# Edge repacking of a graph network kernel: batches of 112 and 96 units in place of 100 and 97

## The edit

The first batch takes 112 units and the second 96, so the tables in memory and the inputs `dst_flat`, `src_flat` and `edge_f` have 208 rows (200 before). The padded rows fill the last unit, so the memset of its tail is gone. The start-up measurements on VectorE now cover the last unit too, with three more small operations. The four loads of a piece, which SyncE's queue issued one behind the other in one group, are issued one in each of four groups, and the masks are made from a piece 12 steps later (16 for the last piece).

```diff
-PACK_LAST = EDGES - (PACKS - 1) * PACK
...
-BATCHES = ((0, 100), (100, PACKS - 100))
+WHOLE_LEAST = len(MOST) + 1
+BATCHES = ((0, 112), (112, 96))
+PACK_ROWS = sum(count for _, count in BATCHES)
...
-PREP_OPS = (33, 34)
+PREP_OPS = (33, 33)
...
-        pack_rel = nc.dram_tensor("pack_rel", [PACK_PAD, STEP], I32).ap()
+        pack_rel = nc.dram_tensor("pack_rel", [PACK_ROWS, STEP], I32).ap()
...
         def piece_made_at(q):
 
-            return (0, PIECE_PACKS * (q + 1) + 20) if q < PIECES_ALL - 1 else (1, 20)
+            return (0, PIECE_PACKS * (q + 1) + 32) if q < PIECES_ALL - 1 else (1, 36)
 
         def piece_loaded_at(q):
 
             l, m = piece_made_at(q)
-            return l, m // GROUP - 2
+            return l, m // GROUP - 2 * BLOCKS
...
-            def piece_load(q):
+            def piece_load(q, part):
 
                 first, end = packs_of(q)
-                sp.wait_ge(packed_whole, 16 * (2 if end <= BATCHES[0][1] else 4))
-                sp.wait_ge(joined, end)
-                if q >= 2:
-                    sp.wait_ge(remasked, q - 1)
-                for b in range(BLOCKS):
-                    half = slice(b * RUN, (b + 1) * RUN)
+                if part == 0:
+                    sp.wait_ge(packed_whole, 16 * (2 if end <= BATCHES[0][1] else 4))
+                    sp.wait_ge(joined, end)
+                    if q >= 2:
+                        sp.wait_ge(remasked, q - 1)
+                b = part % BLOCKS
+                half, here = slice(b * RUN, (b + 1) * RUN), slice(b * RUN * 128, (b + 1) * RUN * 128)
+                if part < BLOCKS:
                     sp.dma_start(idx_all[:, first:end, half].bitcast(I32),
-                                 pack_src[first:end, b * RUN * 128:(b + 1) * RUN * 128].rearrange("u (r g) -> r u g", g=RUN)).then_inc(pack_idx_in, 16)
+                                 pack_src[first:end, here].rearrange("u (r g) -> r u g", g=RUN)).then_inc(pack_idx_in, 16)
+                else:
                     sp.dma_start(pieces_i[q % 2][:, 0:end - first, half],
-                                 pack_rel[first:end, b * RUN * 128:(b + 1) * RUN * 128].rearrange("u (r g) -> r u g", g=RUN)).then_inc(piece_in[q % 2], 16)
+                                 pack_rel[first:end, here].rearrange("u (r g) -> r u g", g=RUN)).then_inc(piece_in[q % 2], 16)
...
                         for q in range(PIECES_ALL):
-                            if piece_loaded_at(q) == (l, g):
-                                piece_load(q)
+                            at_l, at_g = piece_loaded_at(q)
+                            if l == at_l and 0 <= g - at_g < 2 * BLOCKS:
+                                piece_load(q, g - at_g)
...
-            measured_by(nc.vector.tensor_reduce(pair_flags[0:PAIRED, 4:5], measured.rearrange("p j i -> p (j i)"), AX.X, ALU.add))
+            measured_by(nc.vector.tensor_scalar(near[:], row_f[:], PAIRED - 0.5, None, ALU.is_lt))
+            whole_pairs = near[0:PAIRED + 1, :]
+            nc.vector.tensor_tensor(measured[:, 1, :], measured[:, 1, :], whole_pairs.to_broadcast([PAIRED + 1, len(MOST) + len(LEAST)]), ALU.mult)
+            measured_by(nc.vector.tensor_tensor(measured[:, 0, WHOLE_LEAST:WHOLE_LEAST + 1], measured[:, 0, WHOLE_LEAST:WHOLE_LEAST + 1], whole_pairs, ALU.mult))
+            measured_by(nc.vector.tensor_reduce(pair_flags[0:PAIRED + 1, 4:5], measured.rearrange("p j i -> p (j i)"), AX.X, ALU.add))
...
-                    if batch:
-                        squeeze(nc.vector.memset(plane_i[1][count - 1:count, PACK_LAST:], OUTSIDE))
...
-        "edge_f": pad(a["edge_attr_16"], PACK_PAD * PACK).T,
+        "edge_f": pad(a["edge_attr_16"], PACK_ROWS * PACK).T,
```

More of the change, by code:

```diff
@@ L137, in build @@
         rel_tab = nc.dram_tensor("rel_tab", [BLOCKS, STEPS * 128], F32).ap()
-        pack_rel = nc.dram_tensor("pack_rel", [PACK_PAD, STEP], I32).ap()
[L139 to L142, removed]
+        pack_rel = nc.dram_tensor("pack_rel", [PACK_ROWS, STEP], I32).ap()
+        pack_src = nc.dram_tensor("pack_src", [PACK_ROWS, STEP], I32).ap()
+        pack_src_t = nc.dram_tensor("pack_src_t", [PACK_ROWS, STEP], I32).ap()
+        pack_rel_tab = nc.dram_tensor("pack_rel_tab", [BLOCKS, PACK_ROWS * 128], F32).ap()
+        pack_edges = nc.dram_tensor("pack_edges", [PACK_ROWS, 128, 128], F32).ap()
         ident = sb("ident", [128, 128], BF16)
@@ L296, in build @@
         pair_rise = pool_sb[0:PAIRED + 1, STEP:STEP + PACK].bitcast(BF16)
-        measured = run_counts[0:PAIRED, 0:2 * (len(MOST) + len(LEAST))].rearrange("p (j i) -> p j i", j=2)
+        measured = run_counts[0:PAIRED + 1, 0:2 * (len(MOST) + len(LEAST))].rearrange("p (j i) -> p j i", j=2)
         pair_flags = sb("pair_flags", [128, 5])
@@ L1615, in _ @@
                     spot = j * PACK + at
-                    last = nc.vector.tensor_tensor(measured[:, j, i:i + 1], pair_dst[0:PAIRED, spot:spot + 1], pair_dst[0:PAIRED, j * PACK:j * PACK + 1], ALU.subtract)
+                    last = nc.vector.tensor_tensor(measured[:, j, i:i + 1], pair_dst[:, spot:spot + 1], pair_dst[:, j * PACK:j * PACK + 1], ALU.subtract)
             measured_by(last)
@@ L1620, in _ @@
             measured_by(last)
-            measured_by(nc.vector.tensor_reduce(pair_flags[0:PAIRED, 4:5], measured.rearrange("p j i -> p (j i)"), AX.X, ALU.add))
+            measured_by(nc.vector.tensor_scalar(near[:], row_f[:], PAIRED - 0.5, None, ALU.is_lt))
[3 more added lines that the diff above has]
+            measured_by(nc.vector.tensor_reduce(pair_flags[0:PAIRED + 1, 4:5], measured.rearrange("p j i -> p (j i)"), AX.X, ALU.add))
             measured_by(nc.vector.tensor_scalar(far[:], row_f[:], 2.0 * PACK_RATE, -PACK_SLACK, ALU.mult, ALU.add))
             for j in range(2):
-                last = nc.vector.tensor_tensor(measured[:, j, 0:1], pair_dst[0:PAIRED, j * PACK:j * PACK + 1], far[0:PAIRED, :], ALU.subtract)
+                last = nc.vector.tensor_tensor(measured[:, j, 0:1], pair_dst[:, j * PACK:j * PACK + 1], far[0:PAIRED + 1, :], ALU.subtract)
             measured_by(last)
@@ L1631, in _ @@
             for j in range(2):
-                measured_by(nc.vector.tensor_tensor(apart[0:PAIRED], apart[0:PAIRED], measured[:, j, 0:1], ALU.add))
+                measured_by(nc.vector.tensor_tensor(apart[0:PAIRED + 1], apart[0:PAIRED + 1], measured[:, j, 0:1], ALU.add))
             measured_by(nc.vector.tensor_tensor(apart[0:1], apart[0:1], measured[0:1, 0, 1:2], ALU.add))
@@ L2194 @@
         "dst_steps": dst.reshape(STEPS // 2, 2, STEP),
-        "dst_flat": pad(a["dst"], PACK_PAD * PACK + RUN, NODES),
+        "dst_flat": pad(a["dst"], PACK_ROWS * PACK + RUN, NODES),
         "dst_starts": pad(a["dst"], PACK_PAD * PACK, NODES)[::PACK][None],
         "dst_next": pad(a["dst"], padded + RUN, NODES)[after].transpose(2, 0, 1),
-        "src_flat": pad(a["src"], PACK_PAD * PACK),
-        "edge_f": pad(a["edge_attr_16"], PACK_PAD * PACK).T,
+        "src_flat": pad(a["src"], PACK_ROWS * PACK),
+        "edge_f": pad(a["edge_attr_16"], PACK_ROWS * PACK).T,
         "edge_m": edge_m.reshape(GROUPS, GROUP, BLOCKS, 128, RUN, EDGE_DIM).transpose(0, 3, 1, 2, 5, 4).reshape(GROUPS, 128, GROUP * BLOCKS * EDGE_DIM * RUN),
```

## The program it belongs to

```python
# 12,500 nodes, 64 features; 212,500 edges sorted by dst (200,000 random ones and a self loop for each node)
def ref(node_features, edge_index, edge_features, enc_W, enc_b, msg_W1, msg_b1, msg_W2, msg_b2, gru_..., ro_...):
    src, dst = (edge_index[0], edge_index[1])
    h = node_features @ enc_W + enc_b
    for l in range(3):
        cat = concatenate([h[src], h[dst], edge_features], axis=-1)          # 64 + 64 + 16
        m = relu(cat @ msg_W1[l] + msg_b1[l]) @ msg_W2[l] + msg_b2[l]
        agg = segment_sum(m, dst, num_segments=n_nodes)
        h = gru_cell(agg, h, gru_Wih[l], gru_Whh[l], gru_bih[l], gru_bhh[l])
    return relu(h @ ro_W1 + ro_b1) @ ro_W2 + ro_b2
x = layernorm(x + ref(x, ...), axis=-1)
```

## Where the time went without the edit

| | before |
|---|---|
| time, median (lowest to highest) of 3 runs | 6450.19 us (6450.04 to 6456.7) |
| profiled execution: its time, its span | 6460.33 us, 6458.6 us |
| GpSimd busy | 4582.0 us (71%) |
| VectorE busy | 3995.7 us (62%) |
| TensorE matmul busy | 3000.9 us (46%) |
| ScalarE busy | 350.3 us (5%) |
| chain that ended last | GpSimd 46%, issue 19%, SyncE's queue 18%, VectorE 8%, DMA 6%, TensorE 3% |

### Profiler output for the unedited kernel

How to read it: one execution, slowest core, us unless ns; L and a number is a source line. 1 busy time by engine, 2 the same in 40 slices (tenths; PEclk the granted TensorE clock), 3 DMA queues, 4 the chain that set the end, 5 groups by cost and what they waited for, 6 DMA issues and landing times.

```text
span 6458.6 us, 73312 instructions
## 1 busy us (share of the span) xinstructions
PE 3000.9 (46%) x8058; PEld 1656.1 (26%) x8058; DVE 3995.7 (62%) x5440; ACT 350.3 (5%) x542; POOL 4582.0 (71%) x4701
## 2 busy tenths in 40 slices
PE   5555555423333345544444444444644444444444
PEld 4222222211121123322222222222322222222222
DVE  5888887755555556555555555555665555555555
ACT  1000000000000000000000000000000000000001
POOL 7777777765454465777777777777777777777776
PEclk6666666655555566665566566656666666666566
DMA  5233332222122221222222222222222222222221
GB/s 141 53 76 74 75 76 66 55 55 45 50 50 48 52 61 43 48 48 48 47 50 47 47 49 47 47 47 48 49 47 50 48 48 47 47 48 47 47 50 35
DMA packets 518884, 347.93 MB, mean 54 GB/s; under 512 B 247275, under 2 KB 410445, under 8 KB 517909
## 3 DMA queue, kind: packets, MB, share of 16 engines
q0 software_dynamic: 150080, 154.46, 12.6%
q1 hardware_dynamic: 292752, 155.24, 9.4%
q10 hardware_dynamic: 75536, 33.46, 2.1%
HBM read 304.24 MB, written 38.36 MB: 53 GB/s over the span
## 4 chain that ended last, share of the span: by engine, by line
POOL 46%; issue 19%; SPq 18%; DVE 8%; DMA 6%; PE 3%; DVEq 0%; ACT 0%; ACTq 0%; POOLq 0%
POOL p_src L1068 46%; SPq L626 8%; DMA pool_sb<-in_edge_f 3%; SPq L622 2%; SPq L854 2%; SPq L809 1%; DVE pool_sb L1844 1%; DMA state<-state 1%; DVE work_ps L1945 1%; DVE folds L1980 1%; SPq L877 1%; DMA p_src<-p_tab 1%; SPq L868 1%; DVE p_src L1942 1%; SPq L813 1%
## 5 line engine op out<-in xcount | busy, mean ns | idle before, releaser
L1068 POOL DMA_INDIRECT p_src<-p_tab,idx_all x4603 | 4488.9, 975 | 1766.6 <-issue 1399.4
L1942 DVE TENSOR_TENSOR p_src<-work_ps,p_src 128x512 f32<-128x512 f32 x602 | 415.7, 691 | 1723.7 <-DMA p_src<-p_tab,idx_all 1415.6
L1238 PE MATMUL bank<-hot,folds 128*128 128x96 f32 x2408 | 621.0, 405 | 1619.4 <-DVE folds L1980 1613.6
L1219 PE MATMUL work_ps<-w_edges,msg 128*128 128x512 f32 x1204 | 1057.3, 977 | 25.7 <-DMA windows_sb<-q_tab 25.7
L1238 PEld LDWEIGHTS bank<-hot,folds 128*128 128x128 f32 x2408 | 500.0, 288 | 1889.3 <-DVE folds L1980 1830.5
L1975 DVE SCALAR_TENSOR_TENSOR work_ps<-work_ps,rel 128x1024 f32<-128x1024 f32 x602 | 741.5, 1232 | 20.8
L1945 DVE TENSOR_TENSOR work_ps<-p_src,bank 128x1024 f32<-128x1024 f32 x602 | 739.8, 1229 | 20.5
L1980 DVE TENSOR_REDUCE folds<-work_ps 128x256 f32<-128x1024 f32 x602 | 730.2, 1213 | 0.0
L1232 PE MATMUL bank<-hot,enc_w 128*16 128x96 f32 x832 | 150.8, 326 | 1058.8 <-DVE folds L1980 1058.8
L1294 PE MATMUL bank<-state,gate_w 128*128 128x468 f32 x324 | 254.2, 882 | 639.7 <-DVE chunk_sum L2000 336.2
L1844 DVE COPY_PREDICATED pool_sb<-dst_i,pool_sb 100x1095 f32<-100x1095 uint8 (+21 forms) x264 | 303.9, 1151 | 196.9 <-DMA pool_sb<-in_edge_f 185.1
(11 more groups left out here) (227 smaller groups left out, 2222.0 us busy)
## 6 DMA issues: line engine op xcount, KB each, us to landing
p_src<-p_tab ACTq DMA_DIRECT2D x9408, 0.2 KB
p_src<-p_tab SPq DMA_DIRECT2D x9408, 0.2 KB
p_src<-p_tab,idx_all POOLq DMA_INDIRECT x4666, 3.9
msg<-pack_edges SPq DMA_DIRECT2D x98, 256.0 KB
pick<-pack_rel_tab SPq DMA_DIRECT2D x196, 96.0 KB
msg<-in_edge_k SPq DMA_DIRECT2D x52, 256.0 KB
pick<-rel_tab SPq DMA_DIRECT2D x104, 96.0 KB
windows_sb<-q_tab ACTq DMA_DIRECT2D x304, 24.0 KB
```

The lines of the kernel that those rows point to most:

```text
L1068: pool.indirect_dma_start(out=p_src[r][0:rows, t, :], out_offset=None, in_=p_tab[l][0:NODES, :], in_offset=bass.IndirectOffsetOnAxis(ap=id ...
L1219: nc.tensor.matmul(edge_ps[k % 2], attrs[n % 2][:, s, :], w1_edges[:, l, :], start=True, stop=True)
L1238: last = nc.tensor.matmul(fold_ps, folds[:, b, :], hot_all[n % 2][:, s * BLOCKS + b, 1:WINDOW + 1], start=(b == 0), stop=(b == BLOCKS - 1))
L1942: nc.vector.tensor_tensor(rows, edge_ps[k % 2], rows, ALU.add).then_inc(with_edge, 1)
```

## On the chip

The edit saved 5.7% of the run time.

| | before | after |
|---|---|---|
| time, median (lowest to highest) | 6453.0 us (6450.04 to 6456.7), 4 runs | 6087.99 us (6078.82 to 6089.54), 4 runs |
| ratio, 95% interval | | 0.9431 [0.9415, 0.9447] |
| span of the profiled execution | 6458.6 us | 6087.8 us |
| GpSimd busy | 4582.0 us (71%) | 4602.9 us (76%) |
| VectorE busy | 3995.7 us (62%) | 3995.2 us (66%) |

The account below looks back on a forecast made before the run. GpSimd's gathers pace the kernel, except layer 0's second repacking batch, bound by plane loads and stores. Running that batch at the first one's rate saves 310 us: 6450 - 310 = 6140 us, range 6100 to 6190.

Parts of the forecast that it names:

- What bound the kernel before: GpSimd's gathers pace the kernel, except layer 0's second repacking batch, where plane loads and stores bind: 53.3 gathers in 100 us.
- 97 as the number at fault: Second batch's plane copies: cost lies in how 97 rows are shared out, one engine against 10 for 100 rows.
- The load's issue of 17.45 us as the price of a load of 97 rows: Second batch's plane loads: one of 97 rows holds SyncE's queue for 17.45 us, one of 100 rows for 0.70 us.
- The rate after: Second batch at the first one's rate: 586 gathers at 74.2 in 100 us take 790 us, saving 310 of 1100.
- The change of layer: Some of GpSimd's 366.0 us of waits for VectorE belong to the change of layer; the saving is less, 310 us.
- The first batch gains nothing from a better spread: First repacking batch of layer 0: already bound by GpSimd, so the better spread of its copies gives nothing.
- Spreading the piece loads is worth some us at most: Piece loads over four groups: worth some us at most once the queue is free.
- The way to a slower kernel: 112 and 96 rows shared out as badly as 97: first batch 1253 us for 900, about 6800 us; slower, chance 0.015.

## Afterwards

### Why the time fell below the range though the cause held

The main cause: copies of 97 rows, slow because of that number. A store of 97 rows (388 KB) took 21 us to land and a load of 97 rows (409 KB) 22 us, each measured with the other at 112 rows; in the kernel before, the load landed 40.6 us after its issue behind a store, and SyncE's queue, held for 17.45 us in each group, fell behind with the rest of its work. With 96 and 112 rows a store lands in 4.2 us. With the batches alone changed to 112 and 96 the kernel took 6085.2 us, as the full change did (6087.99 us), against 6453.0 us before. The prediction had this cause and sized its gain too low: 6140 us, with 6100 us as the lower bound. The step that failed is the change from layer 0 to layer 1, which it took for time that would stay; 43 us went there.

- **What bound the kernel before.** The prediction had GpSimd's gathers as the pace everywhere but in the second repacking batch of layer 0, where the plane transfers bound. Right: the gathers of that batch went from 53.3 to 76.0 in 100 us, the first batch stayed (668 and 666 gathers in 900 us), and GpSimd's waits for VectorE at its gathers fell from 367.2 to 2.1 us.
- **97 as the number at fault.** Right, and now tested: with batches of 103 and 96 units the first batch became the slow one, at 49.0 gathers in 100 us, and the second ran at 75.2. With 106 and 94 units both batches were slow: a store of 94 rows landed in 11 to 12 us and one of 106 rows in 14.3 to 14.7 us, where one of 97 rows took 21 us. The Trainium skill, DMA: Bandwidth & Descriptors, in its section on why a DMA increments its semaphore by 16, has a copy go to the largest number up to 16 that divides its outer extent: 1 for 97 and 103, 2 for 106 and 94, 16 for 96 and 112. The measured halving from 97 to 94 rows agrees with that rule; no trace here counts the engines themselves. A rule that counts factors of 2 alone would fit these times as well.
- **The load's issue of 17.45 us as the price of a load of 97 rows.** Wrong in the attribution, with no effect on the sum. With loads of 112 rows and stores of 97 rows the issue of a load still took 17.41 us; with loads of 97 rows and stores of 112 it took 0.49 us. The queue was held behind the store: the load's issue ended some 3 us before the store landed. The load has its own cost, its late landing, and it holds the queue at a later issue: with loads of 97 rows alone, the load of the group's inputs, second behind the plane load, took 15.53 us to issue in one group, against 3.68 us in one of the kernel after. Against the full change, stores of 97 rows alone cost 235 us, loads alone 153 us, and both together, in batches of 100 and 97 units, 460 us, all with spread piece loads.
- **The rate after.** Sized a little too low. The prediction took 586 gathers at the first batch's 74.2 in 100 us, 790 us, and so a saving of 310 us. Measured were 684 gathers in 900 us, 76.0 in 100 us; at that rate 586 take 771 us, 19 us less than the 790 us. That stretch also holds the end of the repacking, after which VectorE has less to do.
- **The change of layer: the step that failed.** The prediction saw that GpSimd waited 366.0 us for VectorE and put a part of it down to the change of layer, as time that would stay. None of it lay there: 361.0 us of it came before 2380 us, and the rest before GpSimd ended layer 0 at 2516.8 us. Those waits went, and 43 us more went at the change of layer, which the row of those waits does not hold. The first gather of layer 1, before and then after (timeline: start us, us, what, idle time before it in brackets):

```profile
2560.97 1.05 POOL L1059 DMA_INDIRECT p_src<-p_tab,idx_all  x1 [44.14 <-issue]
```

```profile
2196.74 1.05 POOL L1064 DMA_INDIRECT p_src<-p_tab,idx_all  x1 [0.82 <-issue]
```

Before, the steps that VectorE had begun to sum when GpSimd ended layer 0 (first row, up to 2517 us) were 202 of 208; from 2380 us on it was five to eight steps behind GpSimd, in a ring of 7 slots. After, they were 205 at 2190 us, with the last gather of the layer ending at 2195.9 us (2196.74 less the 0.82 us of idle time), and VectorE was about two steps behind.

```profile
L1945 DVE TENSOR_TENSOR work_ps<-p_src,bank x202: 1228/1229/1230, 118.4 to 2511.0; 128x1024 f32<-128x1024 f32 x101
```

```profile
L1952 DVE TENSOR_TENSOR work_ps<-p_src,bank x205: 1228/1228/1230, 118.8 to 2173.7; 128x1024 f32<-128x1024 f32 x103
```

VectorE's lag of the slow stretch was paid there, where GpSimd must wait for VectorE to come through its last steps (the program has it wait for cleared slots and stored tables; the profile names no releaser). The other kernels bear this out: where the second batch was the slow one, GpSimd stood idle for 40.9 to 48.2 us before its first gather of layer 1 (five kernels, the one before among them); where the second batch had 96 units, for 0.8 to 5.5 us (three kernels), also with the slow batch of 103 units in front. Why the lag lasted from the end of the batch to the end of the layer is in part open; from 2380 to 2600 us the chain before runs for 30.3% of the time through SyncE's queue as it issues rows of `p_tab`.

By the clock of the two profiled executions, the last gather of layer 0 ended 321 us earlier (2516.8 and 2195.9 us), the change of layer took 43 us less, and the rest 7 us less, together the 370.8 us between the two spans. Against the 310 us of the prediction that is 11, 43 and 7 us. Times of one kernel differ by up to 11 us from run to run (6078.82 to 6089.54 us), so only the 43 us are clear of that.

- **The first batch gains nothing from a better spread.** Right, 668 and 666 gathers in 900 us.
- **Spreading the piece loads is worth some us at most.** Right beside the new batches, where no difference can be measured (ratios 0.9438 and 0.9431 with intervals that overlap). With 97 rows it was harmful: alone on the kernel before, it took 6548.1 us, 1.0156 [1.0139, 1.0173] of its time, since four groups grew by 12 us each for a piece, where one group had grown by 20 us: each group with a piece load has one issue of 15 us and more, the second behind the plane load.
- **The way to a slower kernel**, with 112 and 96 rows as slow as 97, did not come about: the issue of a load took 0.63 us.

### What to carry to other kernels

Choose the number of rows of a copy for its divisors: a store of 97 rows took five times as long to land as one of 96, and with the first batch padded from 100 to 112 rows its rate stayed (668 and 666 gathers in 900 us). When a DMA's issue is long, look at the ones issued just ahead of it on the same queue before blaming its own shape. Compare a variant with the kernel that shares all of its other edits: the spread piece loads cost 100 us beside 97 rows and nothing beside 96. When a slow stretch ends, look at the next point where engines have to meet, for a lag that is paid only there, and count its wait among the gains.

### What the runs showed of the hardware that was not expected

- A store of 97 rows (388 KB) held back the issue of the next load for 17 us, whatever the rows of that load (17.45 us with 97 rows, 17.41 us with 112), while its own issue took 0.72 us. A load of 97 rows, issued in 0.49 us, was followed by an issue of 15.53 us two places behind it, where the kernel after has 3.68 us.
- Landing times went with the divisors of the number of rows, not with the bytes: a store of 97 rows took 21 us, of 106 rows 14.3 to 14.7 us, of 94 rows 11 to 12 us, of 96 and 112 rows 4.2 us. 97 rows (388 KB in 21.1 us) are about 19 GB/s.
- Half of the slowness was still enough to bind two batches: with 106 and 94 units the kernel took 6425.39 us, hardly less than with 100 and 97 (6453.0 us), though more than 100 us less than with 100 and 97 and the same spread piece loads (6548.1 us).
- Beside 97-row copies, issuing the four loads of a piece together (20 us more in one group) was cheaper than one in each of four groups (12 us more in each): the long issue of 15 us and more, the second behind the plane load, came once in a group with piece loads, whether with four or with one. What holds the queue there is open.
